# Second layer norm read from PSUM, with the residual added by TensorE, and a feed-forward that starts on half the nodes

### What does this kernel compute?

```
z = _ln(x, ln1_g, ln1_b)
att = _sparse_attention(z, row, col, bias, Wq, bq, Wk, bk, Wv, bv, Wo, bo)   # 8 heads of 64, ends in "@ Wo + bo"
x = x + att
z = _ln(x, ln2_g, ln2_b)
ff = jax.nn.silu(z @ W1 + b1) @ W2 + b2                                      # hidden width 1024
return x + ff
...
# _ln: mu = mean(x), var = var(x); (x - mu) * rsqrt(var + EPS) * g + b
# around the layer: x = _layernorm(x + layer(x)); then the two relational convolutions and another such norm
```

### Which lines change?

The residual plus output bias is made by VectorE in four of the attention steps and put into the PSUM banks of the output product by TensorE, as a product with the identity. The norm reads its blocks from PSUM, and the sum for the later residual is written after it. The values of the last pair go into two banks, half of the nodes each. The hidden products of the first half start when two blocks are turned; the other two are turned after the third and the fourth of them. Epsilon moves into the bias of ScalarE's square root in all four norms.

```diff
--- before.py
+++ after.py
@@ -72,7 +72,9 @@
 PAIRS = H // 2
 STEPS = PAIRS * NC
 LAG = 3
+RESIDUAL_STEP = 8
 TILE0, EV0 = RING, 2
+LATER_ROWS = {1: 2, 3: 3}
 
 COLS = ["L0_gnn_ln1_g", "L0_gnn_ln1_b", "L0_gnn_bq", "L0_gnn_bk", "L0_gnn_ln2_g", "L0_gnn_ln2_b", "L0_gnn_b1"]
 ROWS = ["L0_gnn_bv", "L0_gnn_bo", "L0_gnn_b2", "L1_gnn_bias1", "L1_gnn_bias2"]
@@ -116,6 +118,7 @@
         stats = sb("stats", [P, NC, 6])
         mv = sb("mv", [P, NC, 2])
         rstd = sb("rstd", [P, NC])
+        eps = sb("eps", [P, 1])
         neg_max = sb("neg_max", [P, STEPS, 2])
         sums = sb("sums", [P, STEPS, 2])
         inverse = sb("inverse", [P, STEPS, 2])
@@ -248,7 +251,9 @@
         scattered = [sem(f"scattered{i}") for i in range(2)]
         first_in, sorted_in = sem("first_in"), sem("sorted_in")
         table_in = sem("table_in")
-        var_ready, std_ready = sem("var_ready"), sem("std_ready")
+        var_ready, std_ready, eps_ready = sem("var_ready"), sem("std_ready"), sem("eps_ready")
+        residual_ready, x1_read, first_half_mm, bias_added = (
+            sem(n) for n in ("residual_ready", "x1_read", "first_half_mm", "bias_added"))
         z_ready, z_mm, z_ev = sem("z_ready"), sem("z_mm"), sem("z_ev")
         qk_mm, qk_ev, v_mm, v_ev = sem("qk_mm"), sem("qk_ev"), sem("v_mm"), sem("v_ev")
         apart_ready, target_ready, rhs_ready = sem("apart_ready"), sem("target_ready"), sem("rhs_ready")
@@ -286,6 +291,9 @@
         def slots_batch_of_tile(n):
 
             return (n - (2 * TILES - TILES_BESIDE_SLOTS)) * BATCHES_A_TILE + 1
+
+        def hidden_bank(g):
+            return ((4, 5, 0, 1), (2, 3, 0, 1))[g // NH][g % 4]
 
         def slot_bank(s):
             return SLOT_BANKS[s % len(SLOT_BANKS)]
@@ -382,6 +390,7 @@
             pool.memset(filler, 0.0).then_inc(filled, 1)
             pool.wait_ge(filled, 1)
             pool.memset(filler[:, :, 0:1], -1.0).then_inc(filled, 1)
+            pool.memset(eps[:, :], EPS).then_inc(eps_ready, 1)
             pool.memset(ones_f, 1.0).then_inc(mats_ready, 1)
             pool.memset(ident[:, :], 0.0).then_inc(ident_ready, 1)
             pool.iota(set_diff[:, 0:WHOLE, :], [[P, WHOLE], [-BASES, SET_ROWS]], base=0, channel_multiplier=1,
@@ -466,9 +475,11 @@
             act.wait_ge(cols_in, 16)
             act.activation(gate[:, 0, 0:1], colv[:, 0:1], ACT.Exp, scale=0.0).then_inc(table_in, 1)
 
+            act.wait_ge(eps_ready, 1)
+
             def root_of_variance(n, c):
                 act.wait_ge(var_ready, NC * n + c + 1)
-                act.activation(rstd[:, c:c + 1], rstd[:, c:c + 1], ACT.Sqrt).then_inc(std_ready, 1)
+                act.activation(rstd[:, c:c + 1], mv[:, c, 1:2], ACT.Sqrt, bias=eps[:, :]).then_inc(std_ready, 1)
 
             def transposed_rows(to, bank, r, done, ev):
 
@@ -604,8 +615,12 @@
 
             def heads_out(pair):
 
+                if pair == PAIRS - 1:
+                    act.wait_ge(first_half_mm, 1)
+                    act.activation(heads_t[:, pair, 0:HALF], ps[:, 7, 0:HALF], ACT.Copy).then_inc(head_done, 1)
+                bank, own = (6, slice(HALF, N)) if pair == PAIRS - 1 else (6 + pair % 2, slice(0, N))
                 act.wait_ge(value_mm, pair + 1)
-                act.activation(heads_t[:, pair, :], ps[:, 6 + pair % 2, :], ACT.Copy).then_inc(head_done, 1)
+                act.activation(heads_t[:, pair, own], ps[:, bank, own], ACT.Copy).then_inc(head_done, 1)
 
             act.activation(gate[:, 0, 0:1], colv[:, 0:1], ACT.Exp, scale=0.0).then_inc(table_in, 1)
             for c in range(NC):
@@ -626,16 +641,18 @@
                     heads_out(j // NC - 1)
                 if 0 <= j < STEPS:
                     probs_turned(j)
-            for c in range(NC + 2):
-                if c < NC:
-                    root_of_variance(1, c)
-                if c >= 2:
-                    transposed_gained(z2_t, 4, c - 2, 16, 20, z2_mm, z2_ev)
+            for c in range(NC - 1):
+                root_of_variance(1, c)
+            for r in range(NC // 2):
+                transposed_gained(z2_t, 4, r, 16, 20, z2_mm, z2_ev)
+            root_of_variance(1, NC - 1)
             for g in range(2 * NH):
                 half, m = divmod(g, NH)
                 act.wait_ge(h1_mm, g + 1)
-                act.activation(h1_t[:, m, half * HALF:(half + 1) * HALF], ps[:, m % 4, half * HALF:(half + 1) * HALF],
+                act.activation(h1_t[:, m, half * HALF:(half + 1) * HALF], ps[:, hidden_bank(g), half * HALF:(half + 1) * HALF],
                                ACT.Silu, bias=colv[:, 24 + m:25 + m]).then_inc(h1_ev, 1)
+                if g in LATER_ROWS:
+                    transposed_gained(z2_t, 4, LATER_ROWS[g], 16, 20, z2_mm, z2_ev)
             for c in range(NC + 1):
                 if c < NC:
                     root_of_variance(2, c)
@@ -766,21 +783,22 @@
             dve.wait_ge(cols_in, 16)
             dve.tensor_scalar(bq_scaled[:, :], colv[:, 8:12], -SCALE, None, ALU.mult).then_inc(bq_ready, 1)
 
-            def norm(n, v, to, ready, arrive, lag):
+            def norm(n, v, to, ready, arrive, lag, leave=None):
 
 
                 for c in range(NC + lag):
                     if c < NC:
                         arrive(c)
                         step(dve.bn_stats(stats[:, c, :], v[:, c, :]))
-                        step(dve.bn_aggr(mv[:, c, :], stats[:, c, :]))
-                        dve.tensor_scalar(rstd[:, c:c + 1], mv[:, c, 1:2], EPS, None, ALU.add).then_inc(var_ready, 1)
+                        dve.bn_aggr(mv[:, c, :], stats[:, c, :]).then_inc(var_ready, 1)
                     d = c - lag
                     if d >= 0:
                         dve.wait_ge(std_ready, NC * n + d + 1)
                         step(dve.reciprocal(rstd[:, d:d + 1], rstd[:, d:d + 1]))
                         dve.tensor_scalar(to[:, d, :], v[:, d, :], mv[:, d, 0:1], rstd[:, d:d + 1], ALU.subtract, ALU.mult)\
                            .then_inc(ready, 1)
+                        if leave is not None:
+                            leave(d)
 
 
             dve.wait_ge(x_in, 16)
@@ -876,21 +894,21 @@
                     scale(i - 2)
                 if 1 <= i < STEPS + 1:
                     weigh(i - 1, 1)
-            dve.wait_ge(late_in, 16)
-            for c in range(NC):
-                step(dve.tensor_tensor(x0[:, c, :], x0[:, c, :], row4[:, 0, :], ALU.add))
-
-
-            def bring_x1(c):
-                dve.wait_ge(x1_mm, c + 1)
-                step(dve.tensor_tensor(x1[:, c, :], ps[:, c, :], x0[:, c, :], ALU.add))
-
-            norm(1, x1, z2, z2_ready, bring_x1, 1)
-
-            for c in range(NC):
-                step(dve.tensor_tensor(x0[:, c, :], x0[:, c, :], row4[:, 0, :], ALU.subtract))
-                step(dve.tensor_tensor(x0[:, c, :], x0[:, c, :], x1[:, c, :], ALU.add))
-                step(dve.tensor_tensor(x0[:, c, :], x0[:, c, :], row4[:, 1, :], ALU.add))
+                if RESIDUAL_STEP <= i < RESIDUAL_STEP + NC:
+                    c = i - RESIDUAL_STEP
+                    dve.wait_ge(late_in, 16)
+                    dve.tensor_tensor(x1[:, c, :], x0[:, c, :], row4[:, 0, :], ALU.add).then_inc(residual_ready, 1)
+                    dve.wait_ge(residual_ready, c + 1)
+                    dve.tensor_tensor(x0[:, c, :], x0[:, c, :], row4[:, 1, :], ALU.add).then_inc(bias_added, 1)
+
+
+            def keep_x1(c):
+                dve.tensor_tensor(x0[:, c, :], ps[:, c, :], x0[:, c, :], ALU.add).then_inc(x1_read, 1)
+
+            dve.wait_ge(bias_added, NC)
+            norm(1, ps, z2, z2_ready, lambda c: dve.wait_ge(x1_mm, c + 1), 1, lambda c: keep_x1(c - 1) if c >= 1 else None)
+            keep_x1(NC - 1)
+            dve.wait_ge(x1_read, NC)
 
             def bring_x2(c):
                 dve.wait_ge(x2_mm, c + 1)
@@ -1104,20 +1122,34 @@
                 pe.wait_ge(prob_ev, 2 * NC * (pair + 1))
                 if pair >= 2:
                     pe.wait_ge(head_done, pair - 1)
-                for c in range(NC):
-                    for e in range(2):
-                        h = 2 * pair + e
-                        last = mm(ps[D * e:D * e + D, 6 + pair % 2, :], v[:, c, h * D:(h + 1) * D], probs_of(h)[:, c, :],
-                                  start=c == 0, stop=c == NC - 1)
-                last.then_inc(value_mm, 1)
+                halves = ((6 + pair % 2, slice(0, N)),) if pair < PAIRS - 1 else ((7, slice(0, HALF)), (6, slice(HALF, N)))
+                for bank, own in halves:
+                    if pair == PAIRS - 1 and own.stop == N:
+
+                        pe.wait_ge(head_done, PAIRS - 1)
+                    for c in range(NC):
+                        for e in range(2):
+                            h = 2 * pair + e
+                            last = mm(ps[D * e:D * e + D, bank, own], v[:, c, h * D:(h + 1) * D], probs_of(h)[:, c, own],
+                                      start=c == 0, stop=c == NC - 1)
```

(24 more changed lines are left out.)

### What does the profiler show before the change?

One profiled execution on the slowest core, in us unless ns is written; L12 is line 12 of the kernel. 1 busy time (PEld: TensorE's weight loads), 2 busy tenths in 40 slices (PEclk: granted clock), 3 DMA queues, 4 the chain that ended last, 5 costly groups with the idle time before them and its releaser, 6 DMA issues.

```text
span 621.9 us, 6718 instructions
## 1 busy us (share of the span) xinstructions
PE 527.2 (85%) x2038; PEld 253.0 (41%) x2038; DVE 306.0 (49%) x766; ACT 210.2 (34%) x465; POOL 253.2 (41%) x208
## 2 busy tenths in 40 slices
PE   3467898887541999999998887969999999999996
PEld 1103232222200565666654333438744444444442
DVE  8992854003700788888888669073035001330033
ACT  1214111100003887878718677253201110001200
POOL 9677777777665898989930000000000000000000
PEclk9677989999665999999999999979999999999999
DMA  8995999999795233230040305882000000000001
GB/s 299 410 414 213 389 368 392 414 402 410 266 388 192 83 122 103 102 114 24 1 153 0 136 2 117 219 187 87 0 1 0 0 0 2 0 0 1 0 17 51
DMA packets 25586, 94.50 MB, mean 152 GB/s; under 512 B 4176, under 2 KB 6608, under 8 KB 18768
## 3 DMA queue, kind: packets, MB, share of 16 engines
q1 hardware_dynamic: 20592, 86.97, 38.5%
q10 hardware_dynamic: 864, 5.34, 2.2%
q0 software_dynamic: 4096, 1.78, 1.1%
HBM read 84.41 MB, written 9.67 MB: 151 GB/s over the span
## 4 chain that ended last, share of the span: by engine, by line
PE 60%; POOL 22%; issue 9%; ACT 4%; DVE 4%; DMA 1%; DVEq 0%; POOLq 0%; ACTq 0%
PE ps L948 28%; POOL edge_rows L446 20%; PE ps L1062 17%; PE ps L1153 5%; PE ps L1110 2%; PE ps L970 2%; PE ps L1073 2%; PE ps L1098 2%; DVE neg_max L844 1%; ACT pool_mem L586 1%; PE ps L943 1%; PE ps L1077 1%; ACT pool_mem L592 1%; DMA pool_mem<-edge_rows 1%; DVE stats L775 1%
## 5 line engine op out<-in xcount | busy, mean ns | idle before, releaser
L446 POOL DMA_INDIRECT edge_rows<-pool_mem x128 | 124.4, 972 | 48.1 <-issue 48.1
L830 DVE TENSOR_TENSOR dense<-ps,dense 128x160 f32 x384 | 103.3, 320 | 48.2 <-PE ps L1062 46.3
L1062 PE MATMUL ps<-qk,pool_mem 128*128 128x320 f32 x384 | 108.7, 441 | 19.7 <-ACT pool_mem L557 19.7
L300 POOL TENSOR_TENSOR qk<-pool_mem 128x1280 f32<-128x1280 f32 x48 | 110.8, 2338 | 14.3 <-PE ps L1062 9.1
L970 PE MATMUL ps<-ring,wrows 128*32 128x512 f32 x576 | 89.9, 680 | 21.1 <-DMA ring<-whole 18.5
L1062 PEld LDWEIGHTS ps<-qk,pool_mem 128*128 128x128 f32 x384 | 73.0, 193 | 60.4 <-issue 25.8
L948 PE MATMUL ps<-dense,qk 128*128 128x512 f32 x192 | 83.1, 592 | 0.0
L548 ACT ACTIVATE none<-iota_f,pool_mem 128x128 f32<-128x128 f32 x192 | 61.2, 390 | 3.8 <-DMA pool_mem<-edge_rows 2.3
L948 PEld LDWEIGHTS ps<-dense,qk 128*128 128x128 f32 x192 | 36.2, 190 | 44.0 <-issue 44.0
L948 PE MATMUL ps<-dense 128*128 128x512 f32 x96 | 47.2, 637 | 4.6 <-ACT dense L483 4.6
L970 PEld LDWEIGHTS ps<-ring,wrows 128*32 128x32 f32 x576 | 18.1, 116 | 75.6 <-issue 39.8
(11 more groups left out here) (148 smaller groups left out, 519.8 us busy)
## 6 DMA issues: line engine op xcount, KB each, us to landing
ring<-whole SPq DMA_DIRECT2D x48, 1024.0 KB, 8.7
ring<-left SPq DMA_DIRECT2D x16, 768.0 KB, 8.2
w_rows<-wrows SPq DMA_DIRECT2D x16, 256.0 KB, 7.5
dense<-w_rows SPq DMA_DIRECT2D x16, 256.0 KB
edge_rows<-dense ACTq DMA_DIRECT2D x2, 1296.0 KB, 14.6
pool_mem<-edge_rows ACTq DMA_DIRECT2D x1, 2160.0 KB, 9.0
edge_rows<-pool_mem POOLq DMA_INDIRECT x128
dense<-w SPq DMA_DIRECT2D x4, 512.0 KB, 5.3
```

What stands on the lines that cost most here:

```text
L300: eng.tensor_tensor(batch_of(rhs, b, RHS_TURNS).rearrange("p s (a r) -> p s a r", r=BIN), edges[:, own, 1:1 + NM].unsqueeze(3).to_broadcas ...
L446: pool.indirect_dma_start(out=edge_rows, out_offset=bass.IndirectOffsetOnAxis(ap=edge_idx[:, j:j + 1], axis=0), in_=fields[:, j, :], in_of ...
L830: dve.tensor_tensor(to, got[:, own], to, ALU.add).then_inc(added, 1)
L1062: mm(ps[:, slot_bank(s), 0:SLOT_W], targets[:, s % (TURNS * BATCH), :], rhs[:, s % (RHS_TURNS * BATCH), :], start=True, stop=True).then_in ...
```

### How long did it take before?

| | before |
|---|---|
| median of 3 runs | 624.63 us |
| the profiled execution's own time | 623.68 us |
| its span | 621.9 us |
| TensorE busy (PE) | 527.2 us, 85% |
| VectorE busy (DVE) | 306.0 us, 49% |
| ScalarE busy (ACT) | 210.2 us, 34% |
| GpSimd busy (POOL) | 253.2 us, 41% |
| granted TensorE clock between 406 and 418 us | 0.76 |
| granted TensorE clock between 418 and 446 us | 0.98 |

### Did it help?

About level: a run takes 0.38% more time than it did.

Measured: 626.77 us against 624.14 us for the kernel before, medians of 21 executions each; the ratio is 1.0038, 95% interval 1.0024 to 1.0053. The change makes the kernel 1.5 to 3.3 us slower, 2.4 us by the ratio (the medians lie 2.6 us apart). The profiled execution took 625.82 us.

What follows compares the result with a forecast made beforehand. No single bound: engines wait in turn in steps 8 to 11, then TensorE, VectorE's second norm and TensorE again. 2.1 + 3.44 - 5.1 + 0.9 - 0.4 = +0.9 us, predicting 625.6 us, range 623.8 to 627.4 us.

Steps and rivals of the forecast that it cites:

- Additions in steps 8 to 11: VectorE's two 0.69 us additions per attention step: about 2.1 us reach the products of values, the rest falls into idle time.
- Identity products: Four full-bank products on TensorE, in the stretch where it never waits: all 3.44 us count as added time.
- The norm: Second norm, last values' end to first hidden product: 12.7 us before, about 7.6 us counted after, giving back 5.1 us.
- Transposes between the products: The other two blocks' eight transposes, at 0.11 us each, stand between the hidden products and take back 0.9 us.
- One place was misread: Hidden products before the change: TensorE was taken as the bound from their start at 417.71 us to 445.1 us.
- Epsilon: Its addition leaves the last blocks of the norms after the feed-forward and at the end: about 0.2 us each, 0.4 us.
- The low clock: Hidden products' start: granted clock, 0.76 on average between 406 and 418 us, might still be low; not in the sum.
- the way to a slower kernel: Less dense values in two halves, and hidden products starting at a still low clock: 627.3 us; slower by over 0.2%, 0.40.
- values in two halves that run less densely: Last pair's values on TensorE, split in halves, might run less densely; with the low clock this meant 627.3 us.

### Why the forecast held in its range and missed on the low clock

**The main cause.** The kernel became 2.4 us slower (ratio 1.0038) because the work that was moved to shorten the second norm was put where TensorE and the attention steps had no time to spare. The four identity products took 3.4 us in a stretch in which TensorE never waits: with these four products left out, and with them the residual, the stretch from the second to the last pair's values went from 38.67 back to 35.24 us (35.25 before the change), and the kernel from 626.8 to 624.05 us. VectorE's additions in steps 8 to 11 took 1.76 us more: put after steps 7 and 11 they took nothing, and the kernel took 624.2 us. Together 5.2 us, against 5.0 us that the shorter norm gave. The transposes between the hidden products (0.9 us) and the low clock at their start (1.2 us more than before) turned the balance into a loss. These terms are read from the profiles; by the ratios of many executions these two edits gave 2.9 and 2.2 us, each with an interval of about 0.2% to either side.

**Additions in steps 8 to 11, foreseen at 2.1 us: right in kind, 1.76 us in size.** The mechanism was that the additions of two steps delay the second pair's values and those of two fall into idle time. The reductions of steps 9 and 10 came 1.3 and 1.7 us later, as two additions in a row took 1.33 us, not 1.45.

**Identity products, foreseen at 3.44 us: right.** They took 3.44 us in the chain, and leaving them out gave 3.43 us back.

**The norm, foreseen to give 5.1 us: right.** The first hidden product came 7.88 us after the last values, where 7.6 had been counted, instead of 12.9 us. The low clock has a part in this gain that the forecast didn't name: before, it lay over the last eight transposes ahead of the products, which took 1.97 us where eight take 0.88 us at a clock of 1.00, so that some 1 us of the 5.0 at most is the clock's, an estimate from these two figures. One more part of it was not in the count: the normed block read from PSUM took 0.81 us, and 0.55 us when it was read from SBUF. One such block stands in the chain of waits ahead of the start, 0.26 us more. ScalarE's copies of the turned blocks ended last, as foreseen, and took 2.83 us for both together where 3.0 were counted, so the sum nearly held. By the Trainium skill, VectorE: DVE Perf Modes, "Why PSUM operands drop a tier", an fp32 operand in PSUM keeps this operation at its single rate, while both operands in SBUF allow the double one. The trace agrees in the direction; the factor here is 1.5.

**Transposes between the products, 0.9 us: right.** They show as 0.44 us twice.

One place was misread without an effect on the sum: the hidden products before the change ended at 446.2 us, not at 445.1.

**Epsilon, foreseen to give 0.4 us: wrong.** All that follows the hidden products became 0.13 us shorter. At the end the addition (0.16 us) went, but the square root with a bias read from a tile took 0.30 us instead of 0.21, so 0.1 us was left. After the feed-forward it gave nothing, since TensorE alone sets the end there: the chain holds no VectorE work between the feed-forward and the last products.

**The low clock, left out of the sum and named only as the way to a slower kernel: this is the step that failed.** The sum took over the hidden products at the pace of the kernel before. There the granted clock was 0.5 from about 412 to 419 us, mostly ahead of the hidden products, and cost these about 0.4 us: they took 28.26 us, against 27.8 us in the profile with the clock at 1.0, without its transposes (28.71 less 0.9). With the norm shortened the clock was still 1.0 at 417 us and fell to 0.5 at 418 us, just as the dense work began: 16 records took 5.33 us instead of 3.46, in a second profile 5.26. With three needless matmuls in the gap the clock stayed at 1.0 and they took 3.66 us in both profiles of that kernel. The products with the transposes between them took 30.38 us at the low clock and 28.71 us without it, so it cost 1.7 us, 1.2 us more than before. The forecast's way to a slower kernel named the clock rightly, but as one still low from before; its other half, values in two halves that run less densely, didn't come (3.60 us against 3.61). The Trainium skill, TensorE: Matmul & The Clock Gate, "Part 1: The HAM clock gate", says that "the default state is throttled, and activity releases the throttle". The traces agree in five of the six profiles without needless matmuls in the gap: after a stretch with little work the level is the lower one for a while and returns under the dense products, and how much dense work it catches depends on where they start. In the sixth, with the identity products left out, it stayed at 1.0 over the same gap.

The sum was +0.9 us, 625.6 us. With the clock (+1.2), epsilon (+0.3) and the smaller delay of the additions (-0.3) it comes to +2.1 us, which is what the two profiled spans differ by; that the spans agree so well is partly chance, as a second profile of the changed kernel had a span 1.6 us longer with the same stretches. The measured 626.77 us lies within the forecast range of 623.8 to 627.4 us, and slower by over 0.2% had been given 0.40, as likely as no change. The middle of the forecast was 1.2 us too low, and the range held because its upper end was drawn for a low clock.

What stays open: how the whole kernel fares when the gap is filled. Its hidden stretch was 1.7 us shorter, but in both of its profiles the values of the second pair, long before the gap, ran at the low clock and took 1.7 us more for a reason not found, and its ratio of 1.0028 (1.0007 to 1.0049) overlaps that of the changed kernel.

### What carries over to other kernels?

Price moved work by the stretch that it goes to, not by the engine that it leaves: the same eight additions cost 1.76 us after four tight steps and nothing after two steps in which the engine waited anyway. Moving an addition into a matmul is worth it only where TensorE waits; here a float32 identity product of 512 columns took 0.86 us each on a TensorE that was the bound, against 0.69 us for the addition that it replaced. When a gap ahead of dense products is shortened, look at the granted clock in it: less idle time can mean that the low clock falls on the products, so take their pace from rows at either level.

### What did the runs show of the hardware?

The granted clock fell from 1.0 to 0.5 after TensorE's last dense products, in spite of transposes in between: about 4 us after the last output product in the changed kernel, where TensorE's longest wait in between was 1.7 us, and 3 us in the kernel before. It stayed at 0.5 for 3.4 us in the changed kernel and for over 6 us in the kernel before and in the one with all four blocks turned ahead of the hidden products. In the kernel without identity products it did not fall at all with the same gap. VectorE's scaling of a 128x512 float32 block took 0.55 us from SBUF and 0.81 us from PSUM, while the batch statistics took about 0.69 us from either. Splitting the last values into halves of 256 columns cost nothing: 32 records took 3.60 us, 16 of 512 columns had taken 3.61.
